# Tanh gates, a Newton reciprocal root on VectorE, and the last rows normalised by ScalarE

### Which function is being tuned?

```python
pre_s = s @ sc_ws * a * _inv(S_IN) + agg_s @ lin2_ws * a * _inv(S_MID)            # 96 columns
pre_v = ...                                                                      # 32 vectors of 3
scalars = jax.nn.silu(pre_s[:, :64])
gates = jax.nn.sigmoid(pre_s[:, 64:96])
y = x + jnp.concatenate([scalars, (gates[:, :, None] * pre_v).reshape(n, 96)], axis=-1)
m = jnp.mean(y, axis=-1, keepdims=True)
v = jnp.var(y, axis=-1, keepdims=True)
return (y - m) / jnp.sqrt(v + 1e-5)
```

### What was edited?

The gate is tanh instead of sigmoid. sigmoid(z) is (1 + tanh(z/2))/2: the output weights are scaled by a further half, and VectorE adds 1 to the tanh where it multiplies; the node's `a` now comes in where x is added. The reciprocal root of the variance no longer comes from ScalarE and VectorE's reciprocal but from a first guess by integer arithmetic on the number's bits and three Newton steps on VectorE, in batches of 8, 8, 6 and 3 tiles. With it VectorE makes a shift for each row, so that a row is normalised as y times scale plus shift. GpSimd normalises the first 22 tiles, ScalarE the last 3. There are six stores instead of five. VectorE clears `moments` at the start, and GpSimd's constant for epsilon goes.

```diff
@@ -188,7 +192,8 @@
...
-    NORM_SPLIT = (0, 9, node_tiles - 8, node_tiles)
+    NORM_SPLIT = (0, 8, 16, node_tiles - 3, node_tiles)
+    NORM_LAST = NORM_SPLIT[-2]
...
@@ -251,20 +255,7 @@
 
     WARM_UP = 8
...
-    STORE_SPLIT = (0, 9, node_tiles - 8, node_tiles - 4, node_tiles - 1)
-    NORM_DVE = node_tiles - 6
-
...
+    STORE_SPLIT = (0, 8, 16, NORM_LAST - 3, NORM_LAST, node_tiles - 1)
...
@@ -347,7 +338,6 @@
...
-            pool.memset(eps[:, :], 1e-5).then_inc(s_const, 1)
             pool.memset(ident[:, :], 0.0).then_inc(s_const_step, 1)
...
@@ -386,10 +376,12 @@
...
-            for b in range(len(NORM_SPLIT) - 1):
+            for b in range(len(NORM_SPLIT) - 2):
                 pool.wait_ge(s_rstd, b + 1)
-                for i in range(NORM_SPLIT[b], min(NORM_SPLIT[b + 1], NORM_DVE)):
-                    normalise(nc.gpsimd, i).then_inc(s_norm, 1)
+                for i in range(NORM_SPLIT[b], NORM_SPLIT[b + 1]):
+                    y = y_all[:, i, :]
+                    nc.gpsimd.tensor_scalar(y, y, rstd[:, i:i + 1], shift[:, i:i + 1], ALU.mult, ALU.add)\
+                      .then_inc(s_norm, 1)
...
@@ -431,23 +423,19 @@
                     nc.scalar.activation(sums_sb[:, u, :], sums_ps[u][:, 0:SUMS], ACT.Copy)\
                       .then_inc(s_copied[u], 1)
 
+            rows_of = lambda i: last_rows if i == node_tiles - 1 else P
             for i in range(node_tiles):
-                rows = last_rows if i == node_tiles - 1 else P
+                rows = rows_of(i)
                 act.wait_ge(s_fin, i + 1)
                 if i >= 2:
                     act.wait_ge(s_yv, i - 1)
                 nc.scalar.activation(gate_sb[0:rows, i % 2, :], out_ps[i % len(out_ps)][0:rows, OUT_S:OUT_S + O_S],
-                                     ACT.Sigmoid, scale=node_attr[0:rows, i:i + 1]).then_inc(s_gate, 1)
-                if i + 1 == node_tiles or i in NORM_SPLIT[1:]:
-
-                    b = node_tiles if i + 1 == node_tiles else i
-                    a = NORM_SPLIT[NORM_SPLIT.index(b) - 1]
-                    act.wait_ge(s_mom, b)
-                    variance = moments[:, :].rearrange("p (i m) -> p i m", m=2)[:, :, 1]
-                    for r, lo_tile, hi_tile in batch_parts(a, b):
-                        last = nc.scalar.activation(std[0:r, lo_tile:hi_tile], variance[0:r, lo_tile:hi_tile],
-                                                    ACT.Sqrt, bias=eps[0:r, :])
-                    last.then_inc(s_std, 1)
+                                     ACT.Tanh, scale=node_attr[0:rows, i:i + 1]).then_inc(s_gate, 1)
+            act.wait_ge(s_rstd, len(NORM_SPLIT) - 1)
+            for i in range(NORM_LAST, node_tiles):
+                y = y_all[0:rows_of(i), i, :]
+                nc.scalar.activation(y, y, ACT.Identity, bias=shift[0:rows_of(i), i:i + 1],
+                                     scale=rstd[0:rows_of(i), i:i + 1]).then_inc(s_norm_a, 1)
...
@@ -467,6 +455,7 @@
 
             dve.sem_inc(s_prod, NG)
             dve.sem_inc(s_added, 2)
+            link(nc.vector.memset(moments[:, :], 0.0))
             nc.vector.memset(xb[V_CH:2 * V_CH, :], 0.0).then_inc(s_xb_zero, 1)
             dve.wait_ge(s_weights[0], 16)
             scale((0, S_CH), C_PA, P, 1 / math.sqrt(S_CH))
@@ -512,12 +501,13 @@
...
-            c = 1 / math.sqrt(HID) / math.sqrt(16.0)
+
+            c = 0.5 / math.sqrt(HID) / math.sqrt(16.0)
             width = lambda a, b: sum(n for _, n in TERMS[a:b])
             low, mid, high = (0, V_CH), (V_CH, 2 * V_CH), (2 * V_CH, P)
-            scale((0, S_CH), TERM_AT[0], width(0, 1), 1 / math.sqrt(S_CH))
-            scale((S_CH, P), TERM_AT[0], width(0, 1), 1 / math.sqrt(V_CH))
-            scale(low, TERM_AT[1], width(1, 2), 1 / math.sqrt(V_CH))
+            scale((0, S_CH), TERM_AT[0], width(0, 1), 0.5 / math.sqrt(S_CH))
+            scale((S_CH, P), TERM_AT[0], width(0, 1), 0.5 / math.sqrt(V_CH))
+            scale(low, TERM_AT[1], width(1, 2), 0.5 / math.sqrt(V_CH))
...
@@ -656,6 +646,22 @@
...
+            def rsqrt(a, b):
+
+                m = moments[:, 2 * a:2 * b].rearrange("p (i m) -> p i m", m=2)
+                half, root, t = half_var[:, a:b], rstd[:, a:b], newton[:, a:b]
+                link(nc.vector.tensor_scalar(half, m[:, :, 1], 1e-5, 0.5, ALU.add, ALU.mult))
+                link(nc.vector.tensor_scalar(t.bitcast(I32), half.bitcast(I32), 1, None, ALU.logical_shift_right))
+                link(nc.vector.tensor_scalar(root.bitcast(I32), t.bitcast(I32), -1.0, float(RSQRT_START), ALU.mult,
+                                             ALU.add))
+                for _ in range(3):
+                    link(nc.vector.tensor_tensor(t, root, root, ALU.mult))
+                    link(nc.vector.tensor_tensor(t, t, half, ALU.mult))
+                    link(nc.vector.scalar_tensor_tensor(out=root, in0=t, scalar=1.5, in1=root, op0=ALU.subtract,
+                                                        op1=ALU.mult))
+                nc.vector.scalar_tensor_tensor(out=shift[:, a:b], in0=m[:, :, 0], scalar=-1.0, in1=root, op0=ALU.mult,
+                                               op1=ALU.mult).then_inc(s_rstd, 1)
+
             for i in range(node_tiles):
                 if i == 0:
                     dve.wait_ge(s_xr[0], 16)
@@ -667,30 +673,22 @@
                 gate = gate_sb[0:rows, i % 2, :]
                 t = stage_y[0:rows, i % 2, :]
                 dve.wait_ge(s_gate, i + 1)
-                nc.vector.scalar_tensor_tensor(out=t[:, 0:S_CH], in0=o[0:rows, OUT_S:OUT_S + S_CH], scalar=a,
-                                               in1=gate[:, 0:S_CH], op0=ALU.mult, op1=ALU.mult)
+                nc.vector.scalar_tensor_tensor(out=t[:, 0:S_CH], in0=gate[:, 0:S_CH], scalar=1.0,
+                                               in1=o[0:rows, OUT_S:OUT_S + S_CH], op0=ALU.add, op1=ALU.mult)
                 vectors = t[:, S_CH:].rearrange("p (d k) -> p k d", k=3)
                 last = nc.vector.scalar_tensor_tensor(
-                    out=vectors, in0=o[0:rows, OUT_V[0]:O_ALL].rearrange("p (k d) -> p k d", k=3), scalar=a,
-                    in1=gate[:, S_CH:].rearrange("p (k d) -> p k d", k=1).to_broadcast([rows, 3, V_CH]),
-                    op0=ALU.mult, op1=ALU.mult)
+                    out=vectors, in0=gate[:, S_CH:].rearrange("p (k d) -> p k d", k=1).to_broadcast([rows, 3, V_CH]),
+                    scalar=1.0, in1=o[0:rows, OUT_V[0]:O_ALL].rearrange("p (k d) -> p k d", k=3),
+                    op0=ALU.add, op1=ALU.mult)
                 link(last)
                 y = y_all[0:rows, i, :]
-                nc.vector.tensor_tensor(y, y, t, ALU.add).then_inc(s_yv, 1)
+                nc.vector.scalar_tensor_tensor(out=y, in0=t, scalar=a, in1=y, op0=ALU.mult, op1=ALU.add)\
+                  .then_inc(s_yv, 1)
                 dve.wait_ge(s_yv, i + 1)
                 link(nc.vector.bn_stats(bn[0:rows, i % 2, :], y))
-                nc.vector.bn_aggr(moments[0:rows, 2 * i:2 * i + 2], bn[0:rows, i % 2, :]).then_inc(s_mom, 1)
-                if i + 1 == node_tiles or i - 1 in NORM_SPLIT[1:]:
-
-                    b = NORM_SPLIT.index(node_tiles if i + 1 == node_tiles else i - 1)
-                    dve.wait_ge(s_std, b)
-                    for r, a, z in batch_parts(NORM_SPLIT[b - 1], NORM_SPLIT[b]):
-                        last = nc.vector.reciprocal(std[0:r, a:z], std[0:r, a:z])
-                    last.then_inc(s_rstd, 1)
-                    if NORM_SPLIT[b] > NORM_DVE:
-                        dve.wait_ge(s_rstd, b)
-                        for j in range(NORM_DVE, NORM_SPLIT[b]):
-                            normalise(nc.vector, j).then_inc(s_norm_v, 1)
+                link(nc.vector.bn_aggr(moments[0:rows, 2 * i:2 * i + 2], bn[0:rows, i % 2, :]))
+                if i + 1 in NORM_SPLIT:
+                    rsqrt(NORM_SPLIT[NORM_SPLIT.index(i + 1) - 1], i + 1)

```

More of the change, by code:

```diff
@@ L47 @@
 WINDOW = 32
+RSQRT_START = 0x5f3759df - (1 << 22) - (1 << 31)
 PROD = 2 * S_CH + 9 * V_CH
@@ L167, in build @@
     small = sb("small", [P, 2 * O_S + 2 * FEAT + 2 * 6])
-    eps = sb("eps", [P, 1])
     gate_sb = small[:, 0:2 * O_S].rearrange("p (s c) -> p s c", s=2)
@@ L172, in build @@
     moments = sb("moments", [P, node_tiles * 2])
-    std = sb("std", [P, node_tiles])
+    rstd = sb("rstd", [P, node_tiles])
+    shift = sb("shift", [P, node_tiles])
+    half_var = sb("half_var", [P, node_tiles])
+    newton = sb("newton", [P, node_tiles])
     banks = [nc.alloc_psum_tensor(f"bank{i}", [P, 512], F32) for i in range(8)]
@@ L235, in build @@
     s_mom = sem("moments_ready")
-    s_std = sem("std_ready")
-    s_rstd = sem("reciprocal_of_std_ready")
+    s_rstd = sem("scale_and_shift_ready")
     s_norm = sem("rows_normalised_by_gpsimd")
-    s_norm_v = sem("rows_normalised_by_vector")
+    s_norm_a = sem("rows_normalised_by_scalar")
     s_out = sem("output_stored")
@@ L252, in build @@
     WARM_UP = 8
```

(17 more changed lines are left out.)

### Where does the old version spend its time?

The page is one execution under the profiler, slowest core; times in us unless marked ns, Lnnn a source line. Parts: engine busy times, 40 slices in busy tenths (PEclk is TensorE's granted clock), DMA queues, the critical chain, the costliest instruction groups (busy, mean ns, idle before and its releaser), DMA issues.

```text
span 1120.6 us, 32321 instructions
## 1 busy us (share of the span) xinstructions
PE 885.8 (79%) x10130; PEld 551.7 (49%) x10130; DVE 744.3 (66%) x1975; ACT 134.8 (12%) x296; POOL 803.0 (72%) x844
## 2 busy tenths in 40 slices
PE   4778877788778877788877888788887878778894
PEld 4445444455444544445444454444544444445594
DVE  7566666667666676666766667666676666766574
ACT  2211011110111101110011110111101110111122
POOL 6477777777777777777777777777777777777423
PEclk9899899998998999988999888998999999998997
DMA  5543333433333333333333333333333343433402
GB/s 139 142 100 85 100 92 93 100 85 100 92 93 100 85 100 90 95 100 85 100 91 94 100 85 100 89 95 100 84 101 89 95 100 83 102 88 97 118 1 72
DMA packets 108989, 105.23 MB, mean 94 GB/s; under 512 B 57270, under 2 KB 87520, under 8 KB 108980
## 3 DMA queue, kind: packets, MB, share of 16 engines
q0 software_dynamic: 38880, 66.14, 24.4%
q1 hardware_dynamic: 66708, 36.92, 12.4%
q10 hardware_dynamic: 3392, 2.06, 0.6%
HBM read 100.99 MB, written 4.05 MB: 94 GB/s over the span
## 4 chain that ended last, share of the span: by engine, by line
POOL 38%; issue 37%; DMA 11%; PE 5%; DVE 4%; POOLq 4%; DVEq 0%; SPq 0%; ACT 0%; ACTq 0%
POOL arena L378 37%; DMA arena<-h_table,index 9%; PE bank L833 3%; DMA index<-src_dram 2%; DVE arena L566 2%; POOLq L246 2%; DVE weights L464 1%; POOL arena L266 1%; POOLq L371 1%; POOLq L386 1%; DVE arena L557 0%; PE bank L766 0%; PE bank L723 0%; PE bank L725 0%; POOLq L363 0%
## 5 line engine op out<-in xcount | busy, mean ns | idle before, releaser
L378 POOL DMA_INDIRECT arena<-h_table,index x812 | 768.4, 946 | 267.3 <-issue 237.3
L766 PE MATMUL bank<-arena,selector 128*32 128x160 f32 (+2 forms) x6496 | 378.6, 337 | 180.5 <-DVE arena L566 179.1
L766 PEld LDWEIGHTS bank<-arena,selector 128*32 128x32 f32 x6496 | 232.9, 111 | 279.0 <-DVE arena L566 253.1
L557 DVE TENSOR_TENSOR arena<-bank,arena 128x256 f32<-128x256 f32 x464 | 181.1, 390 | 257.6 <-DMA arena<-h_table,index 242.5
L566 DVE TENSOR_TENSOR arena<-bank,arena 128x288 f32<-128x288 f32 x812 | 334.3, 447 | 0.0
L746 PE MATMUL bank<-weights,hidden 64*128 64x224 f32 x1632 | 236.2, 406 | 0.0
L746 PEld LDWEIGHTS bank<-weights,hidden 64*128 64x128 f32 x1632 | 149.3, 203 | 132.3 <-issue 91.7
L736 PE MATMUL bank<-edges,weights 128*128 128x512 f32 x236 | 149.0, 719 | 24.3 <-DMA edges<-edges_dram 22.6
L416 ACT ACTIVATE hidden<-bank 128x512 f32<-128x512 f32 x118 | 64.2, 544 | 672.2 <-PE bank L736 672.2
L596 DVE TENSOR_TENSOR selector<-arena,attr 128x1024 f32<-128x1024 f32 x116 | 126.8, 1093 | 24.8 <-DVE arena L583 18.7
L583 DVE TENSOR_TENSOR arena<-iota,rel 128x256 f32<-128x256 f32 x116 | 44.7, 386 | 56.6 <-issue 56.6
(11 more groups left out here) (62 smaller groups left out, 223.7 us busy)
## 6 DMA issues: line engine op xcount, KB each, us to landing
edges<-edges_dram SPq DMA_DIRECT2D x59, 256.0 KB, 2.8
arena<-h_table,index POOLq DMA_INDIRECT x812, 3.0
edges<-edges_dram SPq DMA_DIRECT2D x59, 192.0 KB
index<-src_dram SPq DMA_DIRECT2D x174, 2.0 KB
attr<-attr_dram SPq DMA_DIRECT2D x59, 28.0 KB
arena<-x_dram SPq DMA_DIRECT2D x1, 1120.0 KB, 5.8
index<-src_dram SPq DMA_DIRECT2D x58, 1.0 KB
h_table<-arena ACTq DMA_DIRECT2D x1, 880.0 KB, 4.2
```

The lines of the kernel that those rows point to most:

```text
L378: pool.indirect_dma_start(out=gathered[0:rows, j, :], out_offset=None, in_=table, in_offset=bass.IndirectOffsetOnAxis(ap=index[g // 2][0:r ...
L557: nc.vector.tensor_tensor(products[:, g, 0:n, AT_ES:].rearrange("p t (a c) -> p t a c", a=2)[:, :, :, 0:S_CH], wv[:, :, 0:2 * S_CH].rearra ...
L766: last = nc.tensor.matmul(sums_ps[ab][c * WINDOW:(c + 1) * WINDOW, to:to + count * length], selector[:, j * P + c * WINDOW:j * P + (c + 1) ...
```

### How long did it take before?

| | before |
|---|---|
| time, median of 3 runs (lowest to highest) | 1123.5 us (1123.46 to 1123.64) |
| profiled execution: time | 1122.58 us |
| profiled execution: span | 1120.6 us |
| busy: TensorE, VectorE, ScalarE, GpSimd | 885.8, 744.3, 134.8, 803.0 us |
| output matmuls of the last stage | 1059.4 to about 1106.3 us |
| first row normalised, last store issued | 1083.70, 1112.10 us |

### What happened to the run time?

New time over old: 0.9970, so close to no change.

The kernel after took 1120.17 us (median of 14 runs, 1119.04 to 1122.87), the kernel before in the same comparison 1123.37 us (14 runs, 1122.48 to 1125.70). The ratio is 0.9970, with a 95% interval from 0.9962 to 0.9978: 3.2 us less. The profiled execution after took 1120.08 us, with a span of 1118.2 us (before: 1122.58 and 1120.6 us).

A forecast was written before the change was run, and what follows sets the result against it. Bound by the gather loop until the last stage, then by what follows the last tile. Last store 1.05 us later, about 0.5 given back, 0.15 added at the start: 0.7 us more; predicted 1124.3 us, range 1122.4 to 1126.2.

The forecast's parts named there:

- What sets the end: Last stage: the end follows the last tile's VectorE work and stores; last store issued at 1113.15, 1.05 us later than before.
- What a tile costs GpSimd: GpSimd's last batch: six tiles at 0.90 us each, holding the last chain from 1109.4 to 1110.6.
- slower case: Last stage: small VectorE operations with constants stall while GpSimd works; kernel ends at about 1126.0 us; chance of slower 0.18.
- The chain of VectorE for the reciprocal root: Per batch: 13 dependent small VectorE operations of 0.19 us, about 2.45 us, one chain in front of the last three tiles.
- What less queued data gives back: At the last store: less data is queued ahead of it, which gives back about 0.5 us.
- Table loads: Last stage: removing ScalarE's table loads and roots gains little, as they were all but hidden; no separate size given.
- The start: Kernel start: VectorE clears the moments first, putting its first scaling behind GpSimd's clearing too; 0.15 us more.
- The rival that was named: Last stage: small VectorE operations with constants stall beside GpSimd, holding the last chain from 1109.4 to 1110.6; slower, chance 0.18.

### Why was the prediction wrong?

**What sets the end: the step that failed.** The prediction let the program end a fixed time after the last store is issued. In the kernel before, the stores had landed at 1116.3 us, and the program then waited until 1120.3 us for GpSimd to close, which takes 9.2 us from its last instruction. This is the main cause of the measured outcome: after the change GpSimd's last instruction ended 1.9 us after the last tile's gate began, and in the kernel before 4.8 us after it (1108.76 - 1106.84 against 1111.09 - 1106.33). That is 2.8 us less, and the whole time fell by 3.2 us (2.5 to 4.3 by the interval of the ratio). Three runs show that this closing governs the end. With one 0.10 us instruction of no use added to GpSimd near 1113.4 us the changed kernel took 1124.27 us instead of 1120.17. With GpSimd merely left out of the last batch the unchanged kernel fell from 1123.33 to 1117.79 us, though its last store was issued only 0.6 us earlier. With GpSimd's old subtract-and-multiply form put back into the changed kernel it took 1123.34 us, as much as the kernel before.

**What a tile costs GpSimd.** The prediction kept 0.90 us a tile for GpSimd in the new form too (it entered only its slower case). Multiply and add takes 0.49 us (eight tiles in 3.90 us). The Trainium skill, in "Perfetto Trace Analysis", section "GPSIMD Engine Instruction", advises timing this engine by the spacing of consecutive instructions instead of the reported span. Here the two agree, 0.49 us by spacing and 0.50 us by the mean of one. The change to multiply-add is what shortened GpSimd's last batch of six tiles from 5.47 to 2.90 us, and without it the rest of the change brought nothing measurable: two tiles late (in the kernel before) and six tiles earlier (in the changed kernel with the old form put back) end the program at the same time.

**The chain of VectorE for the reciprocal root.** Forecast: 13 dependent small operations of 0.19 us, 2.45 us a batch, in front of the last three tiles. Measured: 0.20 us a step, 2.57 us from the first to the end of the last, and 1.45 us a tile as forecast. Last store forecast at 1113.15, measured at 1114.00: of the difference about 0.5 us is the later start of the stage, 0.1 us the chain, and 0.3 us the three tiles on ScalarE, 1.34 us instead of 1.05. This mechanism was right, and on its own path the change did cost time, as all stores had landed at 1117.2 us instead of 1116.3. But that path set the end neither before nor after: SyncE waited 4.2 us more before, and 1.0 us more after the change, when its stores had landed.

**What less queued data gives back.** Forecast 0.5 us. From the issue of the last store to SyncE's close took 4.2 us before (1112.10 to 1116.3) and 3.2 us after (1114.00 to 1117.2), so 1.0 us. That less data queued is the reason was not tested apart. Off the path too.

**Table loads.** The prediction called them all but hidden. The runs don't contradict it: with them gone but GpSimd's old form in place the time was that of before, and with them kept but GpSimd closing early it was 5.5 us less. In neither run did the loads set the end, so their own price stays unmeasured.

**The start.** Forecast: 0.15 us more, since VectorE's first scaling falls behind GpSimd's clearing. It did: the first scaling lasted 13.58 us beside that clearing (before, it took 0.27 us and the second 13.51), and the three end at 18.67 instead of 18.44 us. But TensorE's projection was through earlier, and GpSimd's first gather began at 38.23 us against 38.38. Single executions differ by more: the last tile's gate began between 1106.33 and 1107.66 us over the six that were profiled.

**The rival that was named.** Small VectorE operations with constants were feared to stall while GpSimd works. In the kernel after GpSimd is done at 1108.76, before the last chain begins at 1109.98. With the old form put back the two overlap, until 1111.70, and two steps of the chain took 0.25 and 0.41 us instead of 0.17: 0.3 us in all. The Trainium skill, in "GPSIMD Engine Reference", section "1. Specifications", says that GpSimd shares its interfaces to SBUF with VectorE and contends with instructions of VectorE that run in a 2-port mode or have two inputs in SBUF. The trace agrees in part. The two slowed steps have one input tile and constants; in which mode they ran it doesn't show. The two steps behind them multiply two inputs in SBUF and ran beside GpSimd in 0.17 and 0.16 us, not slowed. The size is far below the 1.2 us that the prediction priced for it. The prediction's sums are also loose here: 1123.5 plus 0.7 is 1124.2 and not 1124.3, and 1124.3 plus 1.2 is 1125.5; for the other 0.5 us of its 1126.0 no source is given.

### What carries over to other kernels?

Before summing up a tail, look at when each engine closes, not only at when the last store lands: where SyncE still waits after its last transfer, another engine's closing sets the end. Give the engine with the long closing no part of the last work. And an equivalent form of an elementwise operation (multiply and add with a prepared shift) can cost an engine half as much, which a swap of one operator measures in one run.

### What was not expected of the hardware?

- GpSimd's closing DRAIN ended 9.2 us after its last instruction in all six kernels profiled, whether that was a batch of tiles or a 0.10 us clearing, and whether it ended at 1105.86 or at 1113.50 us. What fills these 9.2 us the traces don't show.
- GpSimd's operation with two scalars on 128x160 float32 took 0.50 us as multiply, add, and 0.93 us as subtract, multiply or as multiply, subtract.
- Tanh needed no table load of its own behind silu: the last stage of the kernel before had six loads of 1.28 us, that of the kernel after none.
